# Attention in an already tuned kernel: each phase's probability-times-value products in two runs instead of four, and the maxima transposed ahead of the first

**Profile.** The page is one execution under the profiler, slowest core; times in us unless marked ns, Lnnn a source line. Parts: engine busy times, 40 slices in busy tenths (PEclk is TensorE's granted clock), DMA queues, the critical chain, the costliest instruction groups (busy, mean ns, idle before and its releaser), DMA issues. The chain is left out here.

```text
span 1261.2 us, 23345 instructions
## 1 busy us (share of the span) xinstructions
PE 1210.1 (96%) x8574; PEld 910.0 (72%) x8574; DVE 800.7 (63%) x1682; ACT 689.0 (55%) x954; POOL 361.0 (29%) x282
## 2 busy tenths in 40 slices
PE   7789999999999999999999999999999997999997
PEld 6667777777777777777777777766556885788885
DVE  4566676777777776767777676777855442444443
ACT  4446666666666666666666666656674222222221
POOL 2103233322332232323232233311202651233332
PEclk8999999999999999999999999999999998999999
DMA  5686566678768666677776666666344939733332
GB/s 146 198 229 182 171 184 172 187 208 217 211 200 236 200 191 205 193 209 217 204 220 188 195 185 172 173 187 154 87 132 174 361 129 352 217 55 51 56 53 37
DMA packets 162284, 224.94 MB, mean 178 GB/s; under 512 B 65583, under 2 KB 132023, under 8 KB 162174
## 3 DMA queue, kind: packets, MB, share of 16 engines
q1 hardware_dynamic: 147998, 191.12, 53.2%
q0 software_dynamic: 9216, 16.46, 6.1%
q10 hardware_dynamic: 4960, 15.86, 3.6%
HBM read 128.40 MB, written 93.58 MB: 176 GB/s over the span
## 5 line engine op out<-in xcount | busy, mean ns | idle before, releaser
L781 DVE TENSOR_REDUCE mx<-side 128x1 f32<-128x400 f32 (+2 forms) x1024 | 535.2, 569 | 145.6 <-PE side L505 133.9
L607 ACT ACTIVATE prob<-st 128x1024 f32<-128x1024 f32 (+1 forms) x416 | 412.9, 1022 | 180.2 <-PE st L526 178.4
L505 PE MATMUL side<-kst,qst 96*128 96x400 f32 (+2 forms) x1024 | 325.8, 377 | 4.0 <-DVE mx L781 2.6
L505 PEld LDWEIGHTS side<-kst,qst 96*128 96x128 f32 x1024 | 186.9, 188 | 114.0 <-issue 42.0
L526 PE MATMUL st<-qst,kst 97*128 97x512 f32 (+1 forms) x832 | 264.7, 400 | 1.1 <-ACT prob L607 0.4
L538 PE MATMUL acc<-prob,v 128*32 128x256 f32 (+1 forms) x3328 | 208.1, 383 | 0.0
L526 PEld LDWEIGHTS st<-qst,kst 97*128 97x128 f32 (+1 forms) x832 | 148.1, 186 | 10.4 <-ACT prob L607 2.3
L814 POOL TENSOR_TENSOR clo<-raw,chi 128x768 fp32r<-128x768 f32 (+1 forms) x32 | 60.8, 1902 | 319.5 <-ACT chi L643 319.5
L538 PEld LDWEIGHTS acc<-prob,v 128*32 128x32 f32 (+1 forms) x3328 | 94.2, 109 | 80.2 <-issue 23.6
L1715 POOL DMA_INDIRECT out<-yg,rows_of x39 | 60.8, 1558 | 163.3 <-DMA out<-yg,rows_of 104.3
L820 POOL TENSOR_TENSOR flo<-fc,fhi 128x768 fp32r<-128x768 f32 (+1 forms) x26 | 49.9, 1918 | 180.1 <-ACT fhi L659 180.1
(11 more groups left out here) (197 smaller groups left out, 1687.5 us busy)
## 6 DMA issues: line engine op xcount, KB each, us to landing
kst<-parts_at SPq DMA_DIRECT2D x90, 400.2 KB, 5.8
parts_at<-parts SPq DMA_DIRECT2D x48, 384.0 KB, 6.6
wall<-w_at ACTq DMA_DIRECT2D x10, 1536.0 KB
w_at<-piece_hi SPq DMA_DIRECT2D x27, 512.0 KB, 6.7
w_at<-piece SPq DMA_DIRECT2D x27, 512.0 KB, 5.9
v<-v_at SPq DMA_DIRECT2D x32, 408.0 KB
raw<-ctx_t SPq DMA_DIRECT2D x24, 384.0 KB, 5.5
piece<-gate_up SPq DMA_DIRECT2D x18, 512.0 KB, 4.7
```

The lines of the kernel that those rows point to most:

```text
L505: pe.matmul(side[u.bank][:, 0:w], t.qst[0:96, pair, col * P:(col + 1) * P], t.kst[0:96, pair, o:o + w], start=True, stop=True).then_inc(si ...
L607: act.activation(prob[0:rows, s, :], st[(KT * g + s) % 2][0:rows, :], ACT.Exp, scale=float(DH) ** -0.5).then_inc(exp_done, 1)
L781: dve.tensor_reduce(mx[:, p % 2, hq, r:r + 1], side[u.bank][:, 0:ranges_of(p)[r][1]], AX.X, ALU.max)\
```

**Old kernel.**

- time, median of 3: 1265.03 us (1264.34 to 1265.72)
- span of the profiled execution: 1261.2 us
- PE busy (TensorE matmul): 1210.1 us, 96%
- DVE busy (VectorE): 800.7 us, 63%
- ACT busy (ScalarE): 689.0 us, 55%
- PE busy from 200 to 800 us: 596.50 us of 600
- granted TensorE clock, 200 to 800 us: 1.00

**Computes.**

```python
x = x + xattn(layernorm(x), ctx)      # below
x = x + ffn(layernorm(x))             # 8 experts, top 2, and a shared one

def xattn(ref_feat, sup_feat):        # (8, 256, 256) queries, (8, 1601, 256) keys
    sup = relu(sup_feat @ W_fc.T + b_fc)
    ref = relu(ref_feat @ W_fc.T + b_fc)
    q = (ref @ W_q.T + b_q).reshape(bs, N1, 16, 16)      # 16 heads of 16
    k = (sup @ W_k.T + b_k).reshape(bs, -1, 16, 16)
    aff = einsum('bqhd,bkhd->bhqk', q, k) * (1.0 / sqrt(16))
    p = softmax(aff, axis=-1)
    out_h = einsum('bhqk,bkf->bhqf', p, sup)
    attn = einsum('bhqf,hjf->bqhj', out_h, Wv).reshape(bs, N1, 256) + b_v
    return ref + attn
```

**Change tried.** Two runs of values (six tiles of this phase, seven left for the next) take the place of four (two, four, two, and five left over). `tm`, and the T of step 11, stand ahead of the run of six. The numbers of S ahead of and behind `tm` stay 24 and 8.

```diff
@@ -71,15 +71,16 @@
     ["S", "v 0", "S", "0 xturn 1"],
     ["S"],
     ["S", "S", "v 1", "S", "chi", "S"],
-    ["S", "S", "1 norm", "prev 8", "prev 9", "prev 10", "prev 11", "prev 12", "accout", "S", "0 xchi"],
+    ["S", "S", "1 norm", "S", "prev 6", "prev 7", "prev 8", "prev 9", "prev 10", "prev 11", "prev 12", "accout",
+     "0 xchi"],
     ["S", "S", "f 0", "S", "S"],
     ["S", "f 1", "S", "S"],
-    ["fhi", "S", "out", "V 0", "V 1", "S"],
+    ["fhi", "S", "out", "S"],
     ["S", "S", "0 xfc"],
     ["S", "S"],
-    ["1 xp", "S", "1 xres", "V 2", "V 3", "V 4", "V 5", "tm", "S"],
-    ["S", "S"],
-    ["S", "S", "V 6", "V 7", "S", "S", "S"],
+    ["1 xp", "S", "1 xres"],
+    ["tm", "S", "S", "S", "V 0", "V 1", "V 2", "V 3", "V 4", "V 5", "S"],
+    ["S", "S", "S", "S"],
 ]
```

**Estimate beforehand.** The prediction took TensorE to bound the kernel. Losses of 1.7 us in plain phases and 1.0 in those with xfc or xp, about 1.3 over 27 phases, gave 35 us more: 1300 us, range 1283 to 1312.

**Outcome.** New time over old: 1.0478, so slower.

The changed kernel took 1326.24 us (1320.26 to 1328.68) against 1264.68 us for the kernel before in the same comparison: slower by 61.6 us, a ratio of 1.0478 (95% interval 1.0450 to 1.0506). The forecast was slower, 1300 us, in a range of 1283 to 1312: the measured time lies 14 us above it.

A forecast was written before the change was run, and what follows sets the result against it.

The forecast's parts named there:

- That the values were VectorE's time to catch up: Between out and tm: without the values there, TensorE has about 3.7 us of S and T and waits some 1.4 us.
- The sum of a plain phase: From out to the next phase's first T: 9.9 us before, 5.2 + 5.5 + 0.9 = 11.6 after, net loss 1.7 us.
- The phases with xfc or xp: TensorE has more to do there, but VectorE or the banks also hold it: a loss of 1.0 us taken for each.
- The saved switches: At starts and ends of value runs: two runs fewer save about 2 x (0.13 + 0.1 + 0.1) = 0.65 us a phase.
- That TensorE was full: Where the change acts, 200 to 800 us, TensorE is busy 596.50 of 600 us and bounds the kernel.

**Why the prediction had the direction right and the size wrong.**

**The main cause.** In what follows S is a block of untransposed scores that VectorE reduces, T the transposed scores that ScalarE turns into exponentials, `tm` the transpose of the next phase's maxima, and `xfc` and `xp` are projections of the next queries, each in one phase of four. TensorE's queue is in order, and the change put an item that depends on the end of a long chain, the transposed maxima, ahead of six value tiles that were ready. With that move alone, in the four runs of before, the kernel took 1304.83 us against 1261.29: 43.5 us, and the trace shows it as 26.0 us of waits at that one transpose between 200 and 800 us, 1.06 us in a plain phase. Gathering the values in two runs, with the maxima left behind them, took 1282.84 us against 1261.29: 21.6 us. The two add up to 65 us; the whole change cost 61.6 (1326.24 against 1264.68). The change also moves one T and some S ahead of the values, and that part was not run alone. In the whole change `tm` itself waits less, 0.54 us in a plain phase and 1.51 with `xp`, and TensorE waits besides for the banks and for ScalarE.

**That the values were VectorE's time to catch up: right.** The prediction said that between the transpose of the sums (`out`) and that of the maxima (`tm`) VectorE has a chain of three small operations, six reductions and the combination, which hardly starts earlier when the values go. It ran in the changed kernel almost without a pause, its reductions from 532.14 to 535.11 and the combination at 535.25. It was incomplete: ScalarE's four exponentials, 532.23 to 536.14, fill the same stretch. With score reductions of 100 columns in both orders the difference was still 42.6 us (1270.60 and 1228.05), and only with short exponentials too did it fall to 23.8 (1247.93 and 1224.12).

**The sum of a plain phase: right, in part by luck.** Forecast 1.7 us a phase; measured 1.78 and 1.73 (29.53 against 27.75, 28.43 against 26.70). Its two parts erred in opposite ways: 5.2 us from `out` to `tm` were 4.83, and 5.5 from there to the next phase were 6.02.

**The phases with xfc or xp: this step failed.** The prediction said that TensorE has more to do in them but is also held by VectorE or the banks, and took a loss of 1.0 us for each, less than for a plain one, without working it out. They lost 2.2 us (31.27 against 29.06) and 2.1 us (32.21 against 30.09), more than the plain ones. The extra work does not only fill TensorE's time, it also lengthens the chains that TensorE waits for, and the two kinds do so in different ways.

With `xp`, ScalarE's pass and VectorE's pass stand ahead of the last score reduction, and `tm` waited 1.51 us. It could not come earlier: it starts 26.2 us into the phase before and 26.3 after, while in a plain phase it came 0.4 us earlier (23.9 and 23.5). So what was moved behind it is simply added: from `tm` to the next phase 3.90 us before, 5.94 after.

With `xfc`, no wait shows at `tm`, which starts 25.3 us into the phase before and 24.8 after. There ScalarE's three exponentials stand close behind its pass over `xfc`, so that TensorE waited 0.37 us for one of them and the third S behind `tm` 0.64 us for ScalarE's copy of the row: from `tm` to the next phase 3.8 us before, 6.5 after, against 6.02 in a plain phase. With `tm` alone moved, in four runs, the two kinds lost 1.3 us (30.38 against 29.06) and 2.0 (32.05 against 30.09).

**The clock: left out of the sum.** After five of the waits in the profiled launch the granted clock fell to 0.50, the lower level, and a run of six tiles took 3.95 to 4.48 us instead of 2.80; a phase so hit was 1.7 us longer (33.89 against 32.21). That is some 8 us of the profiled launch, which took 1320.26 us; three other launches of the same kernel took 1325.46 to 1328.68 us and had a mean granted clock of 0.978 to 0.980 in place of 0.984, which would fit more such falls, but they have no trace. That the wait caused the fall was not isolated by a run. No fall came from 90 us to the end of the changed list in the kernel before, nor in the kernel with the two runs and the maxima behind, whose `tm` waits for nothing. But a wait alone does not decide it: with `tm` alone moved, seven waits of 1.97 to 1.98 us brought one fall, and in the changed order seven of about 1.2 us brought none with short reductions and two with short exponentials as well.

Put together, from the first T of the second phase to the end of the last phase with the changed list, 26 phases: thirteen plain ones at 1.75 us, six with `xfc` at 2.2, seven with `xp` at 2.1 and five falls at 1.7 make 59.2 us. Measured over the same phases are 58.5 (111.06 to 907.80 against 110.08 to 848.31). The forecast's 35 us had 1.0 for each phase with `xfc` or `xp`, some 15 us too little over the thirteen, and nothing for the falls, 8.5 us. So the loss of these phases is the larger of the two terms that it lacked.

**The saved switches: read much as forecast, never isolated, and drowned.** The prediction gave each run saved 0.33 us. A run of six took 2.73 us from its start to the next instruction's and one of seven 3.16, so 0.43 us a tile and some 0.15 a run, against the 0.13 that the forecast had read; in the kernel before, S ahead of values took 0.28 us where S in a row take 0.19. The Trainium skill, TensorEngine Tiling, Key Properties, says that changing the tiling mode drains TensorE. The trace fits that but does not show it: in the changed kernel S behind `out` takes 0.29 us too (531.03 to 531.32), and `out` has no values beside it there. And S in a row, which the gathering makes, cost more than that: 0.38 us each where five stood together, and still 0.25 with short reductions.

**That TensorE was full: wrong as a premise.** The prediction opened with TensorE busy 596.50 of 600 us. The same order with reductions of 100 columns took 1228.05 us against 1261.29, so 33 us of what looked like TensorE's time hung on VectorE's reductions. Between 200 and 800 us the score matmuls waited 1.3 us for VectorE's reductions by the profile, and the weight loads ahead of them 15.1. The Trainium skill, Perfetto Trace Analysis, Identifying the Most-Contended Engine, says that matmul busy time is no good measure of the distance from TensorE's limit; the 33 us bear that out here.

**What to carry to other kernels.**

In one in-order queue, an item whose input ends a chain through another engine belongs behind work that is ready: here moving one 0.27 us transpose ahead of ready values cost 43.5 us in 27 phases. Long items that need no evacuation are best spread between those that do, so that the other engines empty the banks meanwhile: merging them here may have saved some 0.33 us a run (an estimate from starts in the trace), but cost 21.6 us in all, with the S behind them waiting for banks. The waits of the weight loads show such pressure where the matmuls' own do not (15.1 us against 1.3 in the kernel before). And a phase with extra work is not a phase with slack: ask whether the extra work lies on the chain that the moved item waits for.

**What the runs showed of the hardware that was not expected.**

In the changed kernel the granted clock fell to its lower level after waits of 1.51 us, and once after one of 0.91 us, in the midst of phases in which TensorE otherwise had matmuls nearly all the time. The fall came only when the values or the S behind the wait were already running. It did not follow every such wait: of the seven phases with `xp` four fell and three did not. Nor did longer waits bring more falls: with the early transpose in the order of four runs, waits of 1.97 to 1.98 us brought a fall in one of the seven such phases, and a wait of 1.42 us in a plain one brought another.
